# Scan kernel with experts: spreading delta on TensorE for the first 16 groups, and preparing the second batch at earlier steps

### What is the reference?

```python
xp = einsum('bld,pd->blp', x, W_x)          # delta_p, B, C
delta = softplus(einsum('blr,dr->bld', delta_p, W_dt) + b_dt)
A_bar = exp(einsum('bld,dn->bldn', delta, A))
Bx = einsum('bld,bln->bldn', delta, B_proj) * x[..., None]
# per token t:
h = A_bar[t] * h + Bx[t]
y[t] = einsum('bdn,bn->bd', h, C[t])
# x = layernorm(x + y + x * D), then experts, then layernorm
```

### What was edited?

TensorE spreads delta for the first 16 groups instead of 8. The first 128 channels' delta of the first batch is no longer written to DRAM, and the delta loads of quads 2 and 3 fall away; delta's ring begins at quad 4. In the first batch the steps that prepare the second are attached to earlier group numbers: two to three sooner on TensorE and one to three on ScalarE, one sooner on GpSimd.

```diff
--- before.py
+++ after.py
@@ -54,7 +54,7 @@
 
 PREP = ["dp", "z0", "z1", "B", "C"]
 FIRST_QUAD = ["x0", "x1", "x2", "x3"]
-NSPREAD = 8
+NSPREAD = 16
 RING = 3
 TURN = ["turn0", "turn1"]
 GATES = [f"{w}{i}" for i in range(NI) for w in "gu"]
@@ -85,9 +85,9 @@
            23: ["scatter1"], 24: ["scatter2"], 25: ["scatter3"], 26: ["scatter4"], 27: ["scatter5"], 28: ["scatter6"],
            29: ["scatter7"]}
 
-TENSOR_0 = {8: ["dp.0"], 9: ["dp.1"], 11: ["z0"], 12: ["z1"], 23: ["C"], 29: ["B"]}
-SCALAR_0 = {11: ["dp"], 13: ["z0"], 14: ["z1"], 15: ["soft"], 16: ["log"], 26: ["C"]}
-POOL_0 = {17: ["delta"], 19: ["dx"]}
+TENSOR_0 = {5: ["dp.0"], 6: ["dp.1"], 9: ["z0"], 10: ["z1"], 23: ["C"], 29: ["B"]}
+SCALAR_0 = {8: ["dp"], 11: ["z0"], 12: ["z1"], 13: ["soft"], 15: ["log"], 26: ["C"]}
+POOL_0 = {16: ["delta"], 18: ["dx"]}
 
 
 SHARED_ACT = {18: 0, 21: 1, 24: 2, 27: 3}
@@ -318,7 +318,7 @@
         wide_in = [[sem(f"wide_{w}_in{k}") for k in range(RING)] for w in ("delta", "dx")]
 
         first = {n: sem(f"first_{n}") for n in ("exp", "log", "delta", "dx")}
-        first_kept = [sem("first_delta_kept"), sem("first_dx_kept")]
+        first_kept = sem("first_dx_kept")
         expanded = sem("expanded")
         b_ready = sem("b_ready")
         wg_ready = sem("wg_ready")
@@ -679,7 +679,7 @@
                         for k in range(2):
                             se.wait_ge(kept[k], kept_with(m - 1))
                     if m == 1:
-                        se.wait_ge(first_kept[1], 64)
+                        se.wait_ge(first_kept, 64)
                     w = filled(se, m, name)
                     rel = rel_of(m)
                     bias = col("bdt")[:, dt:dt + 1]
@@ -1283,8 +1283,8 @@
             def load_wide(k, what):
 
                 b, c = divmod(k, NQ)
-                if b == 0 and c < 4:
-                    sp.wait_ge(first_kept[what], 64)
+                if what == 1 and b == 0 and c < 4:
+                    sp.wait_ge(first_kept, 64)
                 else:
                     sp.wait_ge(kept[what], kept_with(b))
                 if what == 1 and k >= RING:
@@ -1314,11 +1314,9 @@
                 sp.dma_start(rows_of(acc_d, m), src).then_inc(sums_out, 16)
 
             sp.wait_ge(first["dx"], 1)
-            rows_to(0, 1, 0, first_kept[1])
-            rows_to(0, 0, 0, first_kept[0])
+            rows_to(0, 1, 0, first_kept)
             load_wide(1, 1)
             load_wide(2, 1)
-            load_wide(2, 0)
             sp.wait_ge(dx_ready, 1)
             for what in range(2):
                 rows_to(0, what, 1, kept[what])
@@ -1344,7 +1342,8 @@
 
             for k in range(RING, NQ * NB):
                 b, c = divmod(k, NQ)
-                load_wide(k, 0)
+                if k >= NSPREAD // 4:
+                    load_wide(k, 0)
                 load_wide(k, 1)
                 if k == 4:
                     sp.dma_start(wg_raw[:, :, :, :], A["wgu"]).then_inc(shared_in, 16)
```

### What does the profiler show before the change?

One profiled execution on the slowest core, in us unless ns is written; L12 is line 12 of the kernel. 1 busy time (PEld: TensorE's weight loads), 2 busy tenths in 40 slices (PEclk: granted clock), 3 DMA queues, 4 the chain that ended last, 5 costly groups with the idle time before them and its releaser, 6 DMA issues. The chain is left out here.

```text
span 628.1 us, 8244 instructions
## 1 busy us (share of the span) xinstructions
PE 487.6 (78%) x2102; PEld 334.1 (53%) x2102; DVE 404.4 (64%) x567; ACT 240.4 (38%) x402; POOL 293.0 (47%) x258
## 2 busy tenths in 40 slices
PE   5882232676989869778697999999999999999910
PEld 1310000144536545355454778788888888888710
DVE  0688584999999999998998588533333333333204
ACT  3546432851439314443144343522222222222103
POOL 0264754983797738973387150032222233333324
PEclk9565566676997969889699999999999999999975
DMA  2599989999799978997915944423333333332245
GB/s 86 145 293 319 308 263 285 283 299 265 210 288 247 281 213 220 285 255 233 292 50 173 401 148 117 142 43 52 52 51 51 52 54 57 51 52 35 26 97 196
DMA packets 44092, 109.46 MB, mean 174 GB/s; under 512 B 13184, under 2 KB 29568, under 8 KB 34944
## 3 DMA queue, kind: packets, MB, share of 16 engines
q1 hardware_dynamic: 36896, 99.59, 54.3%
q0 software_dynamic: 7152, 9.34, 9.1%
HBM read 91.18 MB, written 19.05 MB: 175 GB/s over the span
## 5 line engine op out<-in xcount | busy, mean ns | idle before, releaser
L1229 POOL TENSOR_TENSOR hc<-h,cc 128x512 f32<-128x512 f32 x128 | 161.2, 1277 | 118.7 <-DVE h L894 87.4
L894 DVE TENSOR_TENSOR_SCAN h<-bank,wide_dx 128x512 f32<-128x512 f32 x128 | 151.2, 1212 | 8.5 <-ACT bank L771 5.4
L1250 POOL DMA_INDIRECT acc_rows<-ob,lst x39 | 60.9, 1561 | 168.8 <-ACT ob L839 159.0
L622 PE MATMUL bank<-w,xbT 128*128 x468 | 117.4, 400 | 1.5 <-DVE ab L1116 0.9
L771 ACT ACTIVATE bank<-wide_delta,aneg 128x512 f32<-128x512 f32 x120 | 80.2, 688 | 63.1 <-DVE h L894 50.7
L622 PEld LDWEIGHTS bank<-w,xbT 128*128 128x128 f32 x468 | 85.1, 188 | 18.6 <-issue 2.0
L877 DVE TENSOR_TENSOR wide_dx<-wide_dx,bank 128x2048 f32<-128x2048 f32 x31 | 70.6, 2278 | 22.0 <-DMA wide_dx<-delta_rows 21.8
L642 PE MATMUL bank<-w,aT 128*128 x312 | 73.8, 379 | 1.7 <-DVE aT L1122 1.7
L1116 DVE TENSOR_TENSOR ab<-bank,sg 128x512 f32<-128x512 f32 x39 | 27.0, 692 | 74.5 <-PE bank L622 71.3
L541 PE MATMUL bank<-xhi,wg_hi 128*128 128x512 f32 x128 | 48.8, 466 | 24.2 <-DVE act L976 16.1
L642 PEld LDWEIGHTS bank<-w,aT 128*128 128x128 f32 x312 | 58.8, 189 | 11.4 <-issue 2.2
(11 more groups left out here) (142 smaller groups left out, 537.2 us busy)
## 6 DMA issues: line engine op xcount, KB each, us to landing
wide_dx<-delta_rows SPq DMA_DIRECT2D x124, 256.0 KB, 5.5
wide_delta<-delta_rows SPq DMA_DIRECT2D x120, 256.0 KB, 5.9
w<-in_w SPq DMA_DIRECT2D x6, 1024.0 KB, 8.1
xb<-slots SPq DMA_DIRECT2D x39, 128.0 KB, 2.1
w_raw<-in_w SPq DMA_DIRECT2D x8, 512.0 KB, 5.6
xT<-in_xT SPq DMA_DIRECT2D x4, 512.0 KB, 6.2
delta_rows<-lnt SPq DMA_DIRECT2D x32, 64.0 KB, 5.7
delta_rows<-rel SPq DMA_DIRECT2D x32, 64.0 KB, 6.6
```

The lines of the kernel that those rows point to most:

```text
L622: mm = nc.tensor.matmul(dst[i % 2][:, :], xbT[:, i % 2, x, k, :], w1_flat[:, ds(base + ((w * DT + k) * 2 + half) * INTER, INTER)], start=( ...
L894: nc.vector.tensor_tensor_scan(out=h[:, n % 4, :], data0=da[(NG * b + n) % 3][:, :], data1=wide[1][(NG * b + n) // 4 % RING][:, n % 4, :], ...
L1229: po.tensor_tensor(out=hc[:, n % 8, :], in0=h[:, n % 4, :], in1=cc[:, b % 2, :], op=ALU.mult).then_inc(hc_ready, 1)
L1250: po.indirect_dma_start(out=acc_d, in_=ob[:, i % 2, :], in_offset=None, compute_op=ALU.add, out_offset=bass.IndirectOffsetOnAxis(ap=lst[:, ...
```

### How fast was the old version?

| what | value |
|---|---|
| time, median of 3 (lowest to highest) | 630.25 us (629.1 to 634.07) |
| the profiled execution's own time / its span | 629.93 us / 628.1 us |
| VectorE busy | 404.4 us, 64% of the span |
| TensorE busy | 487.6 us, 78% |
| VectorE, busy tenths of slices 1 to 22 of 40 (15.7 us each) | 0688584999999999998998 |
| TensorE, slices 23 to 40 | 999999999999999910 after 7 in slice 22 |
| all DMA, GB/s in slices 1 to 8 | 86 145 293 319 308 263 285 283 |
| DMA engines busy, tenths of slices 1 to 8 | 25999897 and above in most later slices of the scan |

### Did it help?

Run time went up by 1.2%.

After the change the kernel takes 637.96 us (median of four runs, 636.17 to 638.96), where the kernel before took 629.67 us (four runs): ratio 1.0116, 95% interval 1.0061 to 1.0170. It is about 1.2% slower.

A forecast was written before the change was run, and what follows sets the result against it. The prediction took VectorE's waits for delta * x loads, behind nearly full DMA engines, to bound the first batch. Saving 7.8 us less 1.8 us for later rows left about 6 us, giving 624 us, range 618 to 630.

The forecast's parts named there:

- VectorE waits for loads of delta * x in a stretch where the DMA engines are full, and 2.25 MB less are worth 7.8 us: First batch, slices 31 to 110 us: 2.25 MB fewer at about 290 GB/s save 7.8 us ahead of the 8.69 us wait.
- The rows of the second batch would be ready about 2 us later, for which the sum takes off 1.8 us: Second batch's rows: ready about 2 us later in spite of earlier steps; 7.8 less 1.8 leaves about 6 us.
- TensorE's expansions would make quad 4 start some 3 us later: Groups 8 to 15 at TensorE's pace: eight more expansions, 1.6 us each, start quad 4 some 3 us later.
- The first projection may wait for x: TensorE's moved first projection of the second batch: may wait for its x load; no size given.
- The other side, TensorE held by the x load in front of group 6, about 633 us: Strongest rival: this hold delays scan and second batch's rows by over 8 us; slower by over 1% had chance 0.10.
- What VectorE loses fills waits that it had anyway: First batch: most of quad 4's some 3 us later start fills waits VectorE had anyway.
- Time won before 104 us should reach the end almost whole: From about 116 us VectorE hardly idles and TensorE's last part follows the scan, so earlier gains reach the end almost whole.
- the gain that was forecast for the change: Whole kernel: about 6 us remaining, to 624 us; chance 0.48 for faster by over 1%.

### Why was the prediction wrong?

The main cause: the first projection of the second batch (dp, which needs that batch's x) was moved from group 8 to group 5, in front of the expansion of group 6 in TensorE's queue, and there its x had not landed. TensorE stood still for 7.25 us, the scan of group 6 started after 6.97 us of idle time on VectorE, and the second batch's first product came 5.76 us later than before, counted from the first scan. With x loaded ahead, and nothing else changed, the kernel took 630.74 us instead of 637.96, and its ratio to the kernel before was 0.9988 (0.9967 to 1.0008) instead of 1.0116 (1.0061 to 1.0170). With the projections back at their old steps the ratio was 0.9966 (0.9920 to 1.0012). With the earlier steps alone, and 8 spread groups as before, it was 1.0126 (1.0073 to 1.0180). So the loss belongs to the earlier steps, and in them to the wait for x.

Point by point:

- *VectorE waits for loads of delta * x in a stretch where the DMA engines are full, and 2.25 MB less are worth 7.8 us.* Right in direction; the size is not shown. From the writing of the second batch's rows (its delta, spread through DRAM) to its first product of delta * x with B it was 38.70 us before and 30.24 us after, 8.46 us less. But with the earlier steps alone, and every load kept, it was 34.10 us, already 4.60 us less, with the rows 7.16 us later. Set beside that run, the change with x loaded early, whose rows come 2.1 us sooner, has 102.36 - 71.75 = 30.61 us: 3.5 us less. So an estimate from these traces for the loads that fell away is between 3.5 and 8.5 us. VectorE's waits for loads between 22 and 112 us fell from 21.8 to 9.1 us, but with all loads kept and the scan later they fell too, to 13.7 us.
- *The rows of the second batch would be ready about 2 us later, for which the sum takes off 1.8 us.* This is the step that failed. They were written 14.22 us later, counted from the first scan, and 8.46 - 14.22 is the 5.76 us that the kernel loses by the second batch's first product. With x loaded early the rows come 71.75 - 25.15 = 46.60 us after the first scan, 5.10 us later than the 41.50 us of the kernel before, so 9.1 of the 14.2 us are gone. Of these, 7.25 us are the wait for x itself; the other 1.8 us come from a faster stretch of TensorE in that run (two expansions in 1.13 us where the kernel after needs 2.08).
- *TensorE's expansions would make quad 4 start some 3 us later.* Counted from the first scan, quad 4 (groups 16 to 19) started at 50.70 us against 35.27, 15.4 us later. With x loaded early 6.3 us were left, and with the projections cut to 16 columns as well 3.3 us. With 16 spread groups and the projections in full at their old steps it was 2.3 us, at a pace of TensorE of about 1.1 us an instruction. So about 3 us fits the eight more expansions; the estimate named the projections and the wait in front of group 6, but gave neither a price, and it didn't foresee some 2 us for each instruction.
- *"The first projection may wait for x."* It was seen and not sized. The landing could have been read: in the kernel before, dp waited 0.81 us for x and began at 41.59 us, long after group 6's expansion had begun at 31.34. A step of TensorE moved ahead of that expansion puts whatever is left of the 41.59 us in front of it; taking 2.25 MB out of the queue brought the landing only to 37.30 us.
- *The other side, TensorE held by the x load in front of group 6, about 633 us.* This is the mechanism that came true. Its price was too low (637.96 us were measured), and with the landing of x read from the trace it would have deserved more than the chance of 0.10.
- *What VectorE loses fills waits that it had anyway.* True for quads 5 to 7: they ran almost without waiting for loads. But the last wait, 8.76 us for the second batch's first quad, hangs on rows that are written only once the scan has come to group 16, so a later scan moves that wait instead of filling it.
- *Time won before 104 us should reach the end almost whole.* For the loss it held: 5.76 us at the second batch's first product are 6.9 us at the last scan (319.3 us after the first scan, 312.4 before), and the time grew by 1.2%. For a gain it isn't shown: with 16 spread groups and the old steps the product came 5.00 us sooner and the last scan 3.8 us, but the ratio was 0.9966 (0.9920 to 1.0012).

Why little gain was left when the wait was gone: dp, z0 and z1 of the second batch stood between expansions, at 2.02 to 2.07 us each. With them cut to 16 columns and x loaded early the kernel took 624.21 us, ratio 0.9877 (0.9852 to 0.9902), 6.5 us less than with x loaded early alone; the traces show 3.5 us of it by the second batch's first product. Against the kernel before, that is about the gain that was forecast for the change, and it appeared only with x early and without the work of the projections. The cut kernel computes less, so it shows a cost and not a better version. How much of this cost is TensorE's slow pace of 2 us an instruction, and how much the projections would cost at the faster pace, no run separates.

TensorE's records agree with what the Trainium skill states in "TensorE: Matmul & The Clock Gate", Part 3, The mechanism: matmuls start and end strictly in the order of the program. Here group 6's expansion, whose delta was ready and whose bank was free from about 30.5 us on, started at 39.25 us, right behind the projection that had waited for x.

### What carries over to other kernels?

Before a step is moved earlier on an engine that works in order, look up when its input lands, and what stands behind it in that queue: an instruction that waits for a load takes with it everything behind it. Relieving a full DMA queue pays only if the work that ends the next wait isn't issued later by the same change; here the stretch behind the rows of the second batch got 8.46 us shorter, and the rows came 14.22 us later. A stretch that got shorter isn't yet a gain of the bytes taken out: it got 4.60 us shorter with no byte taken out, when the preparation was moved and its start came later. When an engine takes over work of another, count all that it does in that stretch, with the gaps between dependent instructions, and not the added instructions alone.

### What did the runs show of the hardware?

Expansions issued one behind the other overlap, and one between two other instructions doesn't: in the kernel after, three in a row lasted 2.29 us (at 62.33 us), a lone one 2.07 us. ScalarE confirms it: behind the pair at 49.08 us its first decay began at 51.19 us and the second at 52.25 us, 1.06 us later and with a copy in between. The Trainium skill says so in "TensorE: Matmul & The Clock Gate", Part 3: small matmuls that are placed on different 32x32 tiles of the array run in it at the same time; neighbouring groups lie on different strips here. So a projection costs more than its own time when it parts two expansions; with projections of 16 columns, 0.61 us, the expansions beside them still took 2.07 us each.

TensorE's pace was not explained by the granted clock. The kernel after had 0.50 (1.2 GHz) throughout 20 to 72 us, with TensorE idle for over 7 us and then busy, and lone expansions of 2.07 us. The runs with 16 spread groups alone and with short projections were granted 1.00 (2.4 GHz) in the rows below (stretch, its length, TensorE busy and count, granted clock, DMA share, GB/s), after much the same work before it; but the first had expansions of 1.12 us there and the second of 2.07 us.

```profile
42.00:46.00 4.00, 4.00 (x12) 1.00 1.02 274
```

```profile
46.00:50.00 4.00, 4.00 (x8) 1.00 1.02 373
```

What sets the pace there stays open; no run was made for it.

Late in the scan the granted clock and the time did go together. From the second batch's first product to the last scan the traces show 236.2 us with the earlier steps alone and 236.0 us with short projections, against 232.1 to 233.4 us in the other four. In the 6 us that begin 53.1 us after that product, TensorE was granted 0.63 and 0.64 there, and 0.87 or 1.00 in the other four. What decides it was not tested. The 3 to 4 us that go with it are more than half of what the whole change costs.
